# Sums of squares of q and k: one VectorE reduction replaced by the accumulator output of ScalarE's squares

### What does this kernel compute?

```python
def _l2norm(x):
    n = jnp.linalg.norm(x, axis=-1, keepdims=True)
    return x / jnp.maximum(n, EPS)
q = (hs @ q_w.T + q_b).reshape(B, L, nh, d)
k = (hs @ k_w.T + k_b).reshape(B, L, nh, d)
v = (hs @ v_w.T + v_b).reshape(B, L, nh, d)
beta = jax.nn.softplus(hs @ b_w.T + b_b)
qn, kn = _l2norm(q / scale), _l2norm(k / scale)
gv = beta[..., None] * v
attn = jnp.einsum('bnhid,bnhjd->bnhij', to_chunks(qn), to_chunks(kn))
out = jnp.einsum('bnhij,bnhjd->bnhid', attn * mask, to_chunks(gv))
out = out * jax.nn.silu(hs @ og_w.T)
return out @ o_w.T + o_b
```

### Which lines change?

Where ScalarE squared all of q (or k) of a tile in one instruction and VectorE reduced the squares of both, ScalarE now squares head by head, eight instructions a tile, and each gives the sum along its row to one column of the sums through the accumulator output. The reduction on VectorE and its semaphore go. The sums have two buffers, and ScalarE waits before it overwrites one until the guard that read it is done; the squares themselves are still written, and nobody reads them.

```diff
             def square(n, what):
                 act.wait_ge(biased[what], n + 1)
-                after(act, summed, n)
-                act.activation(squares[:, what, :], raw[what][n % 2][:, :], ACT.Square)\
-                   .then_inc((q_squared, k_squared)[what], 1)
+                after(act, guard_done, n - 1)
+                for h in range(HG):
+                    at = slice(h * P, (h + 1) * P)
+                    m = act.activation(squares[:, what, at], raw[what][n % 2][:, at], ACT.Square,
+                                       accum_out=sumsq[n % 2][:, what * HG + h:what * HG + h + 1])
+                m.then_inc((q_squared, k_squared)[what], 1)
 
             def sum_squares(n):
                 dve.wait_ge(q_squared, n + 1)
                 dve.wait_ge(k_squared, n + 1)
-                after(dve, guard_done, n - 1)
-                dve.tensor_reduce(sumsq[n % 2][:, :], squares[:, :, :].rearrange("p a (h d) -> p (a h) d", d=P), AX.X,
-                                  ALU.add).then_inc(summed, 1)
-                dve.wait_ge(summed, n + 1)
                 after(dve, inverted, n - 1)
                 dve.tensor_scalar(guarded[n % 2][:, :], sumsq[n % 2][:, :], NORM_EPS2, None, ALU.max).then_inc(guard_done, 1)
```

More of the change, by code:

```diff
@@ L237, in build @@
         gate_projected, gate_ready = sem("gate_projected"), sem("gate_ready")
-        q_squared, k_squared, summed, guard_done, inverted = (sem("q_squared"), sem("k_squared"), sem("summed"),
+        q_squared, k_squared, guard_done, inverted = (sem("q_squared"), sem("k_squared"),
                                                               sem("guard_done"), sem("inverted"))
```

### Where does the old version spend its time?

The page is one execution under the profiler, slowest core; times in us unless marked ns, Lnnn a source line. Parts: engine busy times, 40 slices in busy tenths (PEclk is TensorE's granted clock), DMA queues, the critical chain, the costliest instruction groups (busy, mean ns, idle before and its releaser), DMA issues.

```text
span 2330.2 us, 32531 instructions
## 1 busy us (share of the span) xinstructions
PE 2215.1 (95%) x11436; PEld 1852.0 (79%) x11436; DVE 1349.6 (58%) x2299; ACT 872.5 (37%) x1484; POOL 547.6 (24%) x543
## 2 busy tenths in 40 slices
PE   7899899999989998989999999899999999999998
PEld 6788788777877777877888888788878888888887
DVE  4566566655665666566657565455555545545554
ACT  3433434444434443344444333233333332233332
POOL 2234334333433333333434444100000000000000
PEclk8999999999999999999999999999999999999999
DMA  8353441453533535423313221144334323423221
GB/s 290 136 173 124 171 123 40 143 155 102 145 96 118 151 97 159 136 85 113 105 60 113 91 94 70 46 149 145 108 119 158 97 98 112 167 97 113 95 95 59
DMA packets 192768, 276.40 MB, mean 119 GB/s; under 512 B 99184, under 2 KB 132960, under 8 KB 192608
## 3 DMA queue, kind: packets, MB, share of 16 engines
q1 hardware_dynamic: 192608, 274.33, 36.7%
HBM read 214.79 MB, written 59.51 MB: 118 GB/s over the span
## 4 chain that ended last, share of the span: by engine, by line
PE 48%; DVE 2%; issue 1%; ACT 1%; DVEq 0%; ACTq 0%
PE proj_ps L635 24%; PE out_ps L635 8%; PE s_ps L911 3%; PE av_ps L911 3%; PE kt_ps L911 3%; PE qt_ps L911 3%; PE s_ps L833 1%; PE av_ps L842 1%; PE qt_ps L819 0%; DVE sumsq L1326 0%; PE kt_ps L824 0%; DVE gated L1338 0%; PE misc_ps L714 0%; ACT gated_hi L1044 0%; DVE scores L1319 0%
## 5 line engine op out<-in xcount | busy, mean ns | idle before, releaser
L635 PE MATMUL proj_ps<-w_qkv,h_t 128*128 128x512 f32 x2304 | 624.3, 410 | 8.4 <-DVE v_sb L1313 2.3
L635 PEld LDWEIGHTS proj_ps<-w_qkv,h_t 128*128 128x128 f32 x2304 | 417.1, 192 | 97.5 <-issue 17.8
L635 PE MATMUL proj_ps<-h_t,w_qkv 128*128 128x512 f32 x1800 | 443.3, 391 | 0.9 <-DVE acc L1358 0.9
L591 POOL TENSOR_TENSOR inv_norm<-guarded,minus_half 128x8 f32<-128x8 f32 x128 | 209.4, 1636 | 873.2 <-DVE guarded L1330 873.2
L635 PEld LDWEIGHTS proj_ps<-h_t,w_qkv 128*128 128x128 f32 x1800 | 336.0, 188 | 71.5 <-issue 2.8
L1030 ACT ACTIVATE q_t<-qt_ps 128x512 f32<-128x512 f32 x128 | 76.5, 597 | 425.1 <-PE qt_ps L819 424.9
L635 PE MATMUL proj_ps<-h_t,w_gate 128*128 128x512 f32 x768 | 197.7, 408 | 29.0 <-ACT gate L1050 26.8
L635 PEld LDWEIGHTS proj_ps<-h_t,w_gate 128*128 128x128 f32 x768 | 143.1, 193 | 71.4 <-ACT gate L1050 36.7
L1313 DVE TENSOR_TENSOR q_sb<-proj_ps,bias 128x512 f32<-128x512 f32 x128 | 88.3, 690 | 191.3 <-PE proj_ps L635 178.9
L1326 DVE TENSOR_REDUCE sumsq<-squares 128x8 f32<-128x1024 f32 x128 | 155.6, 1216 | 23.5 <-DVE stage L1234 13.4
L635 PE MATMUL out_ps<-gated_hi,w_out 128*128 128x512 f32 x512 | 159.0, 392 | 3.1 <-ACT gated_hi L1044 2.2
(11 more groups left out here) (183 smaller groups left out, 3094.8 us busy)
## 6 DMA issues: line engine op xcount, KB each, us to landing
w_qkv<-tile_scr SPq DMA_DIRECT2D x100, 768.0 KB, 4.3
w_qkv<-head_scr SPq DMA_DIRECT2D x45, 1024.0 KB, 11.0
head_scr<-stage SPq DMA_DIRECT2D x30, 512.0 KB, 3.0
w_gate<-head_scr SPq DMA_DIRECT2D x15, 1024.0 KB, 4.9
w_out<-head_scr SPq DMA_DIRECT2D x15, 1024.0 KB, 6.7
tile_scr<-stage SPq DMA_DIRECT2D x25, 512.0 KB, 3.2
x_in<-_attn_hidden_states_dram SPq DMA_DIRECT2D x16, 512.0 KB, 5.5
h_scr<-stage SPq DMA_DIRECT2D x16, 512.0 KB, 3.2
```

Source lines behind the costliest of these rows:

```text
L591: pool.tensor_tensor(inv_norm[b][:, :], guarded[b][:, :], minus_half[:, :], ALU.pow).then_inc(inverted, 1)
L635: mm = pe.matmul(out, w, y, start=(j == 0 and m == 0), stop=(3 * j + m == n - 1))
```

### How fast was the old version?

| | |
|---|---|
| time, median of 3 runs | 2330.7 us (2329.98 to 2335.05) |
| profiled execution, its own time | 2331.89 us |
| its span | 2330.2 us |
| TensorE busy | 2215.1 us (95%) |
| VectorE busy | 1349.6 us (58%) |
| ScalarE busy | 872.5 us (37%) |
| GpSimd busy | 547.6 us (24%) |
| mean granted TensorE clock | 0.986 |

### Faster or slower?

New time over old: 0.9778, so faster.

The kernel took 2280.4 us (median of 6 runs, 2276.75 to 2285.82) beside 2331.9 us before (median of 6). The ratio is 0.9778, with a 95% interval from 0.9765 to 0.9791: 2.2% faster, 52 us, where 10 us had been forecast and the range went down to 2302 us.

What follows compares the result with a forecast made beforehand. TensorE, busy 95% of the span, was taken as the bound; some 20 us of its waits should go, about 10 us come back where side pieces delay ScalarE's squares, giving 10 us less: 2320 us, range 2302 to 2345.

Steps and rivals of the forecast that it cites:

- What bounds it: TensorE, busy 95% of the span; the gain is its waits, largest 26.8 us for gate activations, then 15.0 us for banks.
- ScalarE's cost: Eight squares of 128 columns take 2.5 to 4 us a tile against 1.26; most growth falls into idle time before transposes.
- The tile that was read: In the one timeline tile shown, the guard and the bias of v on VectorE come 0.6 to 1.4 us earlier.
- The step that failed: About half of TensorE's 42 us of waits for gate activations and side-piece banks should go, some 20 us.
- The other side: Heads over 0.5 us each make ScalarE fall behind in side-piece tiles, bias of v later; about 2350 us; slower 0.25.

### Why was the prediction wrong in size?

The main cause of the outcome is the 1.22 us reduction that no longer stands on VectorE ahead of the bias of v and the gating product. Before, the kernel took 2331.9 us. With the squares as before and the reduction left out, so that the norms lack their sums, it took 2268.0 us (ratio 0.9718); with the change as made, 2280.4 us (0.9778); with the change and an unread reduction put back at the old place, 2357.5 us (1.0104). The direction was right; the gain was 52 us where 10 had been forecast, outside the range of 2302 to 2345 us.

- **What bounds it: right in kind.** The forecast said that TensorE is the bound, and that it waits for VectorE and ScalarE, for the gate activations above all, which stand behind the gating product (the product with v times the gate) and its upper part (ScalarE's rounded copy of it). An unread reduction between the bias of v and the gating product made the kernel take 2396.1 us, with TensorE waiting 41.3 us for the gate activations (16.7 in the kernel after); behind the gating product it took 2311.1 us. The 85 us between these two, at equal load on VectorE, are the price of a late gating product and its neighbours. The gate activations are the largest single wait, but only 10.1 of the 34.7 us of idle time that went.
- **ScalarE's cost: right in kind, its loss a little low.** The forecast put a square of 128 columns at 0.31 us, with 0.1 to 0.2 us more for handing out the sum, 2.5 to 4 us a tile. It took 0.297 us, and the sum is indeed an instruction of its own, of 0.187 us, but it overlaps the next square: the heads start 0.29 us apart, some 2.4 us for eight. The forecast loss was 10 us; measured are 14 us, as the difference of the ratios 0.9778 and 0.9718. Most of the growth was to fall into ScalarE's idle time ahead of the transposes; that fell by 87 us, where ScalarE's busy time grew by 158.6 us, and its idle time ahead of the squares of k fell by 77 us.
- **The tile that was read: half right.** From the timeline of one tile the forecast said that the guard, VectorE's step that bounds the sums from below, and the bias of v come 0.6 to 1.4 us earlier. In that tile the guard came 1.16 us earlier, but the bias of v only 0.08 us, because TensorE's product with v now released it. In a neighbouring tile, where VectorE's side pieces are longer, the full 1.22 us reached the upper part of the gated output. In the mean of all tiles the guard came 0.97 us earlier, the bias of v and the upper part 0.37 us each. What such a cut is worth differs from tile to tile, and one tile doesn't give it.
- **The step that failed: "about half of the 42 us of waits should go, some 20 us", the forecast's whole gain from the missing reduction.** These were TensorE's two largest waits, for the gate activations and for banks that VectorE's side pieces, its work for other stages, release. With the reduction left out and the squares as before, the gain was 66 us. The share was about right for the two waits: in that kernel they fell from 41.8 to 24.5 us, by 17.3, and with the change as made to 28.8 us, by 13.0. What failed was to let these two stand for the whole gain. With the change as made, another 21.7 us of TensorE's idle time went, from waits of at most 7.4 us each, for the mask, the norm and routing banks and the bias of v; and 16.5 us went from TensorE's busy time at the same number of matmuls, which the forecast put at nothing without a word. Up to about 10 of these are the clock, by estimate: the mean granted clock rose from 0.986 to 0.990, with less time at 1.2 GHz. That the smaller idle time is what kept the clock up is argued, and no run tests it alone. The remaining 6 us or more are not explained. So 13.0, 21.7 and 16.5 us make the 51.2 us that the span lost, net of ScalarE's cost.
- **The other side: did not come.** The forecast's way to a slower kernel was that ScalarE, at over 0.5 us for each head, falls behind. A head took 0.29 us, and ScalarE still waits 337.9 us for the transposes, of 425.1 before.

A further rival, that the gain comes through GpSimd, which gets its sums earlier, is out as the main cause: with the guard early and the unread reduction between it and the bias of v the kernel took 2337.8 us, some 56 us more than without that reduction. The early guard is worth a share: some 20 us against the 2357.5 us with the reduction ahead of it. VectorE's load as the main cause is out too: with the reduction as the last piece of each tile it took 2298.2 us.

The Trainium skill, page "VectorE: DVE Perf Modes", section on the TRN2 errata, gives ScalarE 224 cycles plus one per element at 1.2 GHz for an operation from SBUF to SBUF; an estimate from this is 293 ns for 128 columns. The trace agrees, with 297 ns.

### What carries over to other kernels?

When a piece is taken out of the list of an engine that feeds the bound engine, do not size the gain by the largest rows of waits alone: add up all waits that pass through that list, the small ones too, and allow for busy time that shrinks too. What a piece costs depends on its place: ahead of an instruction that waits for TensorE part of it is hidden, directly behind that wait, on the way to what the next engine needs, nothing is; here the same 1.2 us a tile cost from 17 us in all, as the last piece, to 113 us, between the bias of v and the gating product. Work moved to an engine with idle time is cheap but not free: here the longer squares cost 14 us without the reduction, and 24 us with the reduction still waiting for them.

### What did the runs show of the hardware?

Summing by ScalarE's accumulator output takes a second instruction for each sum, and it overlaps. Timeline after, two heads of one tile:

```profile
707.63 0.30 ACT L1039 ACTIVATE squares<-q_sb 128x128 f32<-128x128 f32 x1
707.83 0.19 ACT L1039 ACTIVATION_READ_ACCUMULATOR squares<-q_sb 128x1 f32 x1
...
707.92 0.30 ACT L1039 ACTIVATE squares<-q_sb 128x128 f32<-128x128 f32 x1
```

The read starts before its square has ended by the record, and the next square before the read has; a head costs 0.29 us.

VectorE's lower part, which has both inputs in SBUF, and GpSimd's scaling slow each other when they meet. Two places of the timeline after, first the lower part (the gated output less its rounded copy) while GpSimd scales q, then the lower part that came first:

```profile
705.80 1.04 POOL L594 TENSOR_TENSOR q_sb<-q_sb,inv_norm 128x512 f32<-128x512 f32 x1
...
705.93 1.46 DVE L1345 TENSOR_TENSOR gated_lo<-gated,gated_hi 128x512 fp32r<-128x512 f32 x1
...
719.49 0.69 DVE L1345 TENSOR_TENSOR gated_lo<-gated,gated_hi 128x512 fp32r<-128x512 f32 x1 [0.70 <-ACT gated_hi L1047]
...
719.59 1.49 POOL L603 TENSOR_TENSOR v_sb<-v_sb,v_scale 128x512 f32<-128x512 f32 x1
```

The later of the two took 0.4 to 0.8 us longer (alone 0.69 on VectorE, 1.04 on GpSimd). In the kernel after, where GpSimd starts earlier in the tile, they meet less, and the lower part's mean went from 1063 to 893 ns, 22 us less over the kernel. Before, then after:

```profile
L1346 DVE TENSOR_TENSOR gated_lo<-gated,gated_hi 128x512 fp32r<-128x512 f32 x128 | 136.0, 1063 | 25.8 <-ACT gated_hi L1044 24.6
```

```profile
L1345 DVE TENSOR_TENSOR gated_lo<-gated,gated_hi 128x512 fp32r<-128x512 f32 x128 | 114.2, 893 | 25.0 <-ACT gated_hi L1047 24.8
```

The Trainium skill, page "GPSIMD Engine Reference", section Specifications, says that GpSimd's SBUF interfaces are shared with VectorE, with contention for VectorE's instructions with two SBUF inputs. The trace agrees with it: the lower part has two such inputs, while the bias of q, with one input in PSUM, stayed at 690 ns in both kernels, though it meets GpSimd's scaling too.
